# Grouped-query attention: keys and values of all groups ahead of an unrolled unit loop

**Profiler page.** The page is one execution under the profiler, slowest core; times in us unless marked ns, Lnnn a source line. Parts: engine busy times, 40 slices in busy tenths (PEclk is TensorE's granted clock), DMA queues, the critical chain, the costliest instruction groups (busy, mean ns, idle before and its releaser), DMA issues. The chain is left out here.

```text
span 2789.5 us, 53429 instructions
## 1 busy us (share of the span) xinstructions
PE 2492.5 (89%) x14664; PEld 2080.2 (75%) x14664; DVE 1888.9 (68%) x4001; ACT 1517.3 (54%) x3747; POOL 1313.9 (47%) x1354
## 2 busy tenths in 40 slices
PE   5999999589899999879996999869989899969998
PEld 2788888468778887668885676657877777858887
DVE  5788888567777777645555556657777777745555
ACT  2566666366667676533332545456767676723333
POOL 2666666256556575322323333245756566513332
PEclk8999999799999999989998798879999999979999
DMA  1000000100000000023331000000000000013332
GB/s 33 13 9 12 10 11 9 49 22 11 10 24 13 20 14 1 13 83 107 109 111 39 1 2 0 28 25 20 17 19 18 19 15 3 1 38 111 111 106 88
DMA packets 103927, 93.98 MB, mean 34 GB/s; under 512 B 12274, under 2 KB 93474, under 8 KB 103716
## 3 DMA queue, kind: packets, MB, share of 16 engines
q1 hardware_dynamic: 103716, 91.49, 10.6%
HBM read 90.14 MB, written 1.32 MB: 33 GB/s over the span
## 5 line engine op out<-in xcount | busy, mean ns | idle before, releaser
L273 POOL TENSOR_TENSOR f0g_prob<-f0g_prob,f0g_rinv 128x128 f32<-128x128 f32 (+3 forms) x256 | 218.2, 852 | 207.3 <-DVE f0g_rinv L266 207.2
L273 POOL TENSOR_TENSOR f1g_prob<-f1g_prob,f1g_rinv 128x128 f32<-128x128 f32 (+3 forms) x256 | 217.7, 850 | 207.7 <-DVE f1g_rinv L266 207.7
L260 ACT ACTIVATE f1g_prob<-f1g_S,f1g_negmax 128x128 f32<-128x128 f32 (+3 forms) x256 | 136.0, 531 | 135.3 <-DVE f1g_negmax L250 135.1
L260 ACT ACTIVATE f0g_prob<-f0g_S,f0g_negmax 128x128 f32<-128x128 f32 (+3 forms) x256 | 136.0, 531 | 135.1 <-DVE f0g_negmax L250 134.9
L1676 POOL TENSOR_TENSOR f1e_scaled<-f1e_gate,f1e_weight 128x512 f32<-128x512 f32 x66 | 85.1, 1290 | 240.2 <-ACT f1e_gate L1663 237.3
L1676 POOL TENSOR_TENSOR f0e_scaled<-f0e_gate,f0e_weight 128x512 f32<-128x512 f32 x66 | 85.1, 1290 | 240.1 <-ACT f0e_gate L1663 237.2
L273 POOL TENSOR_TENSOR a_prob<-a_prob,a_rinv 128x512 f32<-128x512 f32 x128 | 133.1, 1040 | 130.7 <-DVE a_rinv L266 127.9
L298 DVE TENSOR_TENSOR f1g_pt_lo<-f1g_T,f1g_pt_hi 128x128 fp32r<-128x128 f32 (+3 forms) x256 | 123.6, 483 | 65.8 <-ACT f1g_pt_hi L292 65.5
L298 DVE TENSOR_TENSOR f0g_pt_lo<-f0g_T,f0g_pt_hi 128x128 fp32r<-128x128 f32 (+3 forms) x256 | 123.6, 483 | 65.5 <-ACT f0g_pt_hi L292 65.2
L273 POOL TENSOR_TENSOR b_prob<-b_prob,b_rinv 128x128 f32<-128x128 f32 (+3 forms) x128 | 91.7, 719 | 136.0 <-DVE b_rinv L266 135.9
L292 ACT CAST f0g_pt_hi<-f0g_T 128x128 fp32r<-128x128 f32 (+3 forms) x256 | 109.7, 429 | 53.4 <-PE f0g_T L280 49.7
(11 more groups left out here) (425 smaller groups left out, 9753.6 us busy)
## 6 DMA issues: line engine op xcount, KB each, us to landing
f0e_weight<-w_table SPq DMA_DIRECT2D x33, 512.0 KB, 3.6
f1e_weight<-w_table SPq DMA_DIRECT2D x33, 512.0 KB, 3.6
f0g_wq_raw<-in_L_ffn_Wq SPq DMA_DIRECT2D x32, 128.0 KB, 2.3
f0g_wo_raw<-in_L_ffn_Wo SPq DMA_DIRECT2D x32, 128.0 KB, 2.1
f0m_raw<-in_L_ffn_Wg SPq DMA_DIRECT2D x32, 128.0 KB, 2.1
f0m_raw<-in_L_ffn_Wu SPq DMA_DIRECT2D x32, 128.0 KB, 2.2
f0m_raw<-in_L_ffn_Wd SPq DMA_DIRECT2D x32, 128.0 KB, 2.2
f1g_wq_raw<-in_L_ffn_Wq SPq DMA_DIRECT2D x32, 128.0 KB, 2.3
```

The costliest lines, as they stand in the source:

```text
L260: act.activation(self.prob[par][:, t, 0:self.used(t)], self.S[t % 2][:, 0:self.used(t)], ACT.Exp, bias=bias[:, n], accum_out=self.rowsum[: ...
L273: pool.tensor_tensor(part, part, self.rinv[:, n].broadcast_to([P, w]), ALU.mult).then_inc(self.normed.sem, 1)
```

**Timings so far.**

| what | value |
|---|---|
| time, median of 3 runs | 2794.26 us |
| span of the profiled execution | 2789.5 us |
| instructions | 53429 |
| TensorE matmul (PE) busy | 2492.5 us (89%) |
| VectorE (DVE) busy | 1888.9 us (68%) |
| ScalarE (ACT) busy | 1517.3 us (54%) |
| GpSimd (POOL) busy | 1313.9 us (47%) |
| mean granted TensorE clock | 0.949 of full |

**Computes.**

```python
# inside the feed-forward block: NH, KVH, HD = 32, 4, 128
h = _rmsnorm(hidden_states, ln1_w)
q = _rope((h @ Wq).reshape(B, S, NH, HD), pos)
k = _rope((h @ Wk).reshape(B, S, KVH, HD), pos)
v = (h @ Wv).reshape(B, S, KVH, HD)
k, v = jnp.repeat(k, 8, axis=2), jnp.repeat(v, 8, axis=2)
scores = jnp.einsum('bqhd,bkhd->bhqk', q, k) / jnp.sqrt(jnp.float32(HD))
scores = jnp.where(causal, scores, -1e9)
attn = jax.nn.softmax(scores, axis=-1)
o = jnp.einsum('bhqk,bkhd->bqhd', attn, v).reshape(B, S, NH * HD) @ Wo
x = hidden_states + o          # then a mixture of 32 experts
```

**Change tried.** All keys and values of the 4 groups are made ahead of the units: eight key jobs (rotated), three query jobs, and eight value jobs of 128 tokens by 512 columns, now with fp32r products in three parts. The rotation uses two pairs of temporaries there, one pair later. The unit loop is unrolled in all 64 units and keeps one query job a unit. The weights of keys, values and the first four heads' queries are split during the norm ahead of the phase, on ScalarE and GpSimd. Probabilities are stored without the upper triangle (row tile t takes 128(t+1) columns), and their buffers hold the key and value weights at the start. The weight buffer of the output projection lies in a part of hT, which the value jobs no longer read. The softmax scale is split evenly on queries and keys, so both use one pair of tables.

```diff
-GQA_UNITS = BATCH * GQA_REP
-def gqa_jobs():
-    jobs = []
-    for u in range(GQA_UNITS):
-        ahead = u + 3
-        jobs.append((u, "q", ahead % GQA_UNITS, ahead >= GQA_UNITS, "A"))
-        for at, kind, which, nxt in ((2, "k", 1, False), (4, "v", 1, False), (9, "k", 0, True), (11, "v", 0, True)):
-            if u == at:
-                jobs.append((u, kind, which, nxt, "B"))
-    return jobs
+GQA_PER = BATCH * GQA_REP
+GQA_UNITS = GQA_KV * GQA_PER
+GQA_START = [("k", 0, 0), ("q", 0), ("v", 0), ("v", 1), ("q", 1), ("v", 2), ("k", 0, 1), ("v", 3), ("q", 2), ("v", 4),
+             ("k", 1, 0), ("v", 5), ("k", 1, 1), ("v", 6), ("k", 2, 0), ("v", 7), ("s", 0), ("k", 2, 1), ("s", 1),
+             ("k", 3, 0), ("s", 2), ("k", 3, 1), ("s", 3)]
...
+    def prob_part(self, par, t, lo, hi):
+        base = P * t * (t + 1) // 2 if self.compact else SEQ * t
+        return self.prob[par][:, base + lo:base + hi]
...
+    def split_hi(self, act):
+        act.wait_ge(self.wk_in.sem, self.wk_in.at(16))
+        act.copy(self.wk_hi, self.wk_raw).then_inc(self.wk_hi_done.sem, 1)
+        self.split_wq_hi(act, 0)
+        act.wait_ge(self.wv_in.sem, self.wv_in.at(16))
+        act.copy(self.wv_hi, self.wv_raw).then_inc(self.wv_hi_done.sem, 1)
+        for n in range(1, 4):
+            self.split_wq_hi(act, n)
...
+        temps = [(spare[:, 0, :], spare[:, 1, :]), (first.prob[1][:, 0:SEQ], first.prob[1][:, SEQ:2 * SEQ])]
...
+        def temp(n):
+            return temps[n % 2 if n < N_START else 0]
+        def bank(n):
+            return (X, *acc)[n % 3] if n < N_START else X
...
+        def rotate_cos(dve, job):
+            n = nth(job)
+            dve.wait_ge(projected.sem, projected.at(n + 1))
+            dve.wait_ge(full_done.sem, full_done.at(before(n) + 1))
+            dve.tensor_tensor(temp(n)[0], bank(n)[:, :], cos[:, :], ALU.mult).then_inc(cos_done.sem, 1)
+        def rotate_swap(act, job):
+            n = nth(job)
             act.wait_ge(cos_done.sem, cos_done.at(n + 1))
+            if before(n) >= 0:
+                wait_low(act, before(n))
+            act.copy(temp(n)[1][0:64, :], bank(n)[64:128, :])
+            act.copy(temp(n)[1][64:128, :], bank(n)[0:64, :]).then_inc(x_read.sem, 1)
...
+        def values_pe(pe, t):
+            pe.wait_ge(first.wv_lo_done.sem, first.wv_lo_done.at(1))
+            pe.wait_ge(v_lo_done.sem, v_lo_done.at(t - 2))
+            toks = slice(t * P, (t + 1) * P)
             for kt in range(KT):
+                ins = split_product(pe, v_bank(t)[:, :], (c.hT_hi[:, kt, toks], c.hT_lo[:, kt, toks]),
+                                    (first.wv_hi[:, kt, :], first.wv_lo[:, kt, :]), kt == 0, kt == KT - 1)
+            ins.then_inc(v_projected.sem, 1)
...
+                for job in GQA_START:
+                    if job[0] == "v":
+                        values_pe(pe, job[1])
+                    elif job[0] == "s":
+                        scores(pe, 0, job[1])
+                    else:
+                        rotate_pe(pe, job)
+                pe.wait_ge(v_lo_done.sem, v_lo_done.at(TILES))
                 pe.wait_ge(a.cleared.sem, a.cleared.at(4))
+                pe.wait_ge(k_lo_done.sem, k_lo_done.at(len(GQA_KEYS)))
+                for U in range(GQA_UNITS):
                     for t in range(QT):
-                        if u + 1 < GQA_UNITS or not last:
-                            scores(pe, g, u + 1, t)
-                        a.turn(pe, 16 * g + u, u % 2, t)
-                        if t == 0:
-                            for job in jobs_of(u, "A", last):
-                                job_pe(pe, job, g)
+                        if U + 1 < GQA_UNITS:
+                            scores(pe, U + 1, t)
+                        a.turn(pe, U, U % 2, t)
+                        if t == 0 and ahead(U):
+                            rotate_pe(pe, made(U))
...
-                        if t == 2:
-                            for job in jobs_of(u, "B", last):
-                                job_pe(pe, job, g)
...
-            norm_phase(c, f"{name}n2", y, True, weight=column("L0_ffn_ln1_w"))
+            norm_phase(c, f"{name}n2", y, True, weight=column("L0_ffn_ln1_w"), beside=first)
```

More of the change, by code:

```diff
@@ L181, in _ @@
             def _(act):
+                if beside is not None:
+                    beside.split_hi(act)
                 act.wait_ge(shifted.sem, shifted.at(1))
@@ L215, in __init__ @@
         self.O = c.ps(ctx, f"{name}_O")
-        self.prob = [sb(f"prob{n}", [P, QT, SEQ]) for n in range(2)]
-        self.pt_hi = [sb(f"pt_hi{n}", [P, QT, SEQ], F32R) for n in range(2)]
-        self.pt_lo = [sb(f"pt_lo{n}", [P, QT, SEQ], F32R) for n in range(2)]
+        if shared is not None:
+            self.prob, self.pt_hi, self.pt_lo = shared.prob, shared.pt_hi, shared.pt_lo
+        else:
+            self.prob = [sb(f"prob{n}", [P, QT * SEQ]) for n in range(2)]
+            self.pt_hi = [sb(f"pt_hi{n}", [P, QT * SEQ], F32R) for n in range(2)]
+            self.pt_lo = [sb(f"pt_lo{n}", [P, QT * SEQ], F32R) for n in range(2)]
+        self.step = PT_STEP if self.compact else SEQ
         self.negmax = sb("negmax", [P, 2 * QT])
@@ L927, in __init__ @@
         self.tables, self.wk_in, self.wv_in = sem("tables"), sem("wk_in"), sem("wv_in")
[L928 to L932, removed]
+        self.wq_in = [sem(f"wq_in{n}") for n in range(4)]
+        self.wk_hi_done, self.wk_lo_done = sem("wk_hi_done"), sem("wk_lo_done")
@@ new lines, in split_lo @@
+    def split_lo(self, pool):
+        pool.wait_ge(self.wk_hi_done.sem, self.wk_hi_done.at(1))
+        pool.tensor_tensor(self.wk_lo, self.wk_raw, self.wk_hi.bitcast(F32), ALU.subtract).then_inc(self.wk_lo_done.sem, 1)
+        self.split_wq_lo(pool, 0)
+        pool.wait_ge(self.wv_hi_done.sem, self.wv_hi_done.at(1))
+        pool.tensor_tensor(self.wv_lo, self.wv_raw, self.wv_hi.bitcast(F32), ALU.subtract).then_inc(self.wv_lo_done.sem, 1)
+        for n in range(1, 4):
+            self.split_wq_lo(pool, n)
@@ L947, in gqa_phase @@
 def gqa_phase(c, name, y, first):
     nc = c.nc
[L955 to L969, removed]
+    N_START = len(GQA_ROTATED)
@@ L978, in gqa_phase @@
-        wq_raw, wo_raw, wk_raw, wv_raw = first.wq_raw, first.wo_raw, first.wk_raw, first.wv_raw
-        wq_hi, wq_lo = sb("wq_hi", [P, GQA_REP, KT, P], F32R), sb("wq_lo", [P, GQA_REP, KT, P], F32R)
+        cos, sin, eye16, mask16 = first.cos, first.sin, first.eye16, first.mask16
+        tables, wq_lo_done = first.tables, first.wq_lo_done
+        spare = c.hT[:, :, :].rearrange("p k t -> p (k t)").rearrange("p (n m) -> p n m", m=SEQ)
+        wo_raw = [spare[:, 2 + n // 2, n % 2 * HID:(n % 2 + 1) * HID] for n in range(4)]
@@ L994, in gqa_phase @@
[L994 to L1029, removed]
-            else:
-                pe.wait_ge(wv_in.sem, wv_in.at(16 * (gg + 1)))
-                for t in range(QT):
-                    tok = which * SEQ + t * P
-                    for kt in range(KT):
-                        ins = pe.matmul(out[:, t * P:(t + 1) * P], c.hT[:, kt, tok:tok + P], wv_raw[:, kt, :],
-                                        start=kt == 0, stop=kt == KT - 1, skip_group_check=True)
-                ins.then_inc(projected.sem, 1)
-                return
-            toks = slice(half * SEQ, half * SEQ + SEQ)
@@ new lines, in gqa_phase, with nth, before, wait_low @@
+        out_done, flushed = sem("out_done"), sem("flushed")
+        def nth(job):
+            return GQA_ROTATED.index(job) if job in GQA_ROTATED else N_START + job[1] - 3
+        def before(n):
+            return n - 2 if n < N_START else n - 1
+        def temp(n):
+            return temps[n % 2 if n < N_START else 0]
+        def bank(n):
+            return (X, *acc)[n % 3] if n < N_START else X
+        def wait_low(eng, n):
+            job = GQA_ROTATED[n] if n < N_START else ("q", n - N_START + 3)
+            if job[0] == "k":
+                eng.wait_ge(k_lo_done.sem, k_lo_done.at(GQA_KEYS.index(job) + 1))
+            else:
+                eng.wait_ge(q_lo_done.sem, q_lo_done.at(job[1] + 1))
@@ new lines, in place, with rotate_pe @@
+        def place(job, hi):
+            if job[0] == "k":
+                return (k_hi if hi else k_lo)[:, job[1], job[2] * SEQ:(job[2] + 1) * SEQ]
+            return (q_hi if hi else q_lo)[job[1] % 4][:, :]
+        def rotate_pe(pe, job):
+            n = nth(job)
+            pe.wait_ge(x_read.sem, x_read.at(n - 2 if n < N_START else n))
+            if job[0] == "k":
+                pe.wait_ge(first.wk_lo_done.sem, first.wk_lo_done.at(1))
+                cols = slice(job[1] * P, (job[1] + 1) * P)
+                w = [(first.wk_hi[:, kt, cols], first.wk_lo[:, kt, cols]) for kt in range(KT)]
+                b = job[2]
+            else:
+                g, u = divmod(job[1], GQA_PER)
+                b, h = divmod(u, GQA_REP)
+                pe.wait_ge(wq_lo_done.sem, wq_lo_done.at(GQA_REP * g + h + 1))
```

(189 more changed lines are left out.)

424 lines of the change are left out of this document (138 added, 286 removed).

**Estimate beforehand.** The prediction took TensorE to bound the grouped-query phase. Per phase 22 (matmuls) + 13 (bank X waits) + 3 (unrolling) - 10 (lead-in) = 28 us, 56 us for two phases: 2738 us, range 2700 to 2778.

**After the run.** Change in run time: -2.2%.

The kernel after the change takes 2731.11 us (median of 4 runs, 2729.84 to 2732.35) against 2794.72 us for the kernel before (4 runs, 2793.14 to 2795.41): ratio 0.9775, 95% interval 0.9761 to 0.9789. That is 63.6 us less.

A forecast was written before the change was run, and what follows sets the result against it.

The forecast's parts named there:

- the gain in the loop: Unit loop of a phase: 22 us of matmuls, 13 us of bank X waits and 3 us of loop turns saved.
- the loss in the lead-in: Jobs made ahead of the units: 38 us against some 28 before, so 10 us lost a phase.
- the pricing of a job as TensorE's work plus a part of its waits for bank X: Seven key and seven value jobs leaving a phase's loop: 22 us of matmuls and 13 us of waits credited.
- the reading that TensorE, busy 75.26 of 80 us, bounds the phase: Grouped-query phase, 620 to 700 us: no other engine passes 61.17 us, so work taken from the loop is largely on the path.
- Unrolling: Unit loop: three loop turns removed in a phase, an estimated 3 us saved.
- two temporaries limit the overlap: Lead-in: TensorE needs 27 us, other engines about as much each; with limited overlap it was put at 38 us.
- The feared case of rotations one after the other: Lead-in: eleven rotations at about 6 us each add 40 us a phase; with returning stalls 2825 us; slower had chance 0.06.
- Storing without the triangle: Probabilities in the units: storage changes addresses, not sizes of instructions, so no gain or loss.

**Why the prediction was right, and which terms were not.**

- The main cause of the measured gain is that the key and value jobs left the unit loops. Taking 24 of the 28 jobs out of the old kernel, unrolled, made it 86.5 us faster (2778.03 to 2691.55 us), 3.6 us a job. The traces show where: the six long units of a group (10.7 to 13.1 us, in a third group whose 16 units took 154.4 us before and take 135.6 us after) hold such a job or stand beside one; a unit with only a query job is as long as it was, 8.1 to 8.5 us before and 8.3 us after.

- The forecast of 2738 us against 2731.11 us came out of two terms that were both too small. It put the gain in the loop at 38 us a phase and the loss in the lead-in, the jobs ahead of the units, at 10 us. Measured are 54.6 us (600.9 to 546.3 us from the first transposition to the last) and 23.5 us (26.6 to 50.1 us from the first key matmul to the first transposition). That the net of the two, forecast at 28 us a phase, came to 31 us is luck: errors of 17 and 14 us nearly cancelled.

- The step that failed in the loop is the pricing of a job as TensorE's work plus a part of its waits for bank X, 22 + 13 us for 14 jobs, 2.5 us each. A job cost 3.6 us, and taking TensorE's part of it away gave back only 0.4 us. With each job cut to one matmul, an estimated 37 us of TensorE work less in the program, the old kernel unrolled gained only 6.9 us: waits for X rose from 21.5 to 38.1 us a phase. With neither matmuls nor bank X, the jobs' copies, sums and splits still in place, it gained 11 us over 28 jobs; with the key's sum behind the next maximum on VectorE, all work kept, 12 us. So the jobs' work on VectorE, ScalarE and GpSimd is enough to keep nearly all of the cost: with nothing of the jobs left on TensorE, 16 units took 149.7 us, against 150.8 us with the whole jobs and 136.2 us without them. In the traces this work stands ahead of maxima and exponentials in these engines' order (one exponential waited 2.96 us for such a maximum, and TensorE's next scores 0.93 us for an exponential). No run left only the matmuls and the bank, so whether they alone would cost as much stays open, as does how the cost is shared between the three engines.

- Hence the reading that TensorE, busy 75.26 of 80 us, bounds the phase was only half true: it fits units with a query job alone, where TensorE has no idle time (20.00 of 20 us late in the phase, before and after), not those beside a key or value job. The Trainium skill (Perfetto Trace Analysis, Identifying the Most-Contended Engine) says that the busy share of matmuls is no good measure of how near TensorE is to its limit, because pipelined matmuls look shorter in a trace. The run with one matmul for a job agrees that the share misleads, though for another cause, the waits: of an estimated 37 us of work 6.9 us came back.

- Unrolling was estimated at 3 us a phase, 6 us in all. With the loop unrolled and nothing else changed the kernel took 2778.03 us, 15.0 us less. The trace shows about 2 us at each turn, and 0.1 to 0.3 us in several other units.

- The lead-in was put at 38 us; it takes 50.1 us. The step that failed is its pace: the prediction said that two temporaries limit the overlap, but gave that no price. The 11 rotations go at 3.9 us each for the most part, since ScalarE's copy waits for a pair of temporaries to come free, while TensorE's matmuls for one take 1.4 us and all its work there was done 10 us before the units began. With a third pair the pace was 2.7 us and the kernel took some 10 us less (2720.49 us, its ratio to the kernel before 0.9738 against 0.9775); the rest is by the trace GpSimd, which makes a sine product, a low part and a normalisation in turn (1.26 to 1.48 us each) without a gap up to the end. The feared case of rotations one after the other, 6 us each, did not come: two ran at a time.

- Not in the forecast: in the early units TensorE waits four times, 9.6 us in the first phase and 9.5 us in the second, for the split of the query weights of heads 4 to 7, which the change does in the units and not in the norm. It lies inside the 546.3 us of the units.

- The sum by the runs: 15.0 us for unrolling, 28 jobs at 3.6 us (an estimate from 24, and from two runs 5.6 us apart) 101 us, less 47 us for two lead-ins, 69 us; measured 63.6 us. The waits for query weights go the right way and are larger than the difference: with them the sum is 50 us, so it is closed to some 14 us only.

- Storing without the triangle was put at nothing. No run has it alone; the exponential takes 531 ns as before and the normalisation 834 against 852 ns. The old kernel without the jobs, with the old storage, needs 136.2 us for 16 units against 135.6 us, which leaves little for it.

**What to carry to other kernels.**

Price a side job in a tight pipeline by the length of the units that hold it against units that don't, in the same trace: here 3.6 us by experiment and 3.8 us by the units of the unrolled kernel ((150.8 - 135.6) / 4), where TensorE's work said 1.6 us. A job that every engine runs in its own fixed order can cost nearly as much without its matmuls as with them: here taking 28 jobs off TensorE returned 11 us, taking 24 of them away whole 86.5 us. A batch of such jobs ahead of the loop costs its chain divided by the number of buffer pairs (3.9 us a rotation with two, 2.7 with three), not its matmuls, until one engine is busy throughout, as GpSimd was here with three pairs; so count the temporaries first.

**What the runs showed of the hardware.**

Some VectorE instructions that read only SBUF became longer while GpSimd worked. In the norm ahead of the phase, eight products took 5.15 us with GpSimd splitting weights beside them, against 2.19 us before (527.26 to 529.45); a sum of the rotation took 1.77 us under a GpSimd subtraction, against 0.69 us without one; a product that reads PSUM kept 0.69 us beside a GpSimd product, and the norm's statistics, which read SBUF, kept 0.41 us each beside a GpSimd subtraction (523.63 to 525.99). VectorE, and then GpSimd over the same times, in the kernel after:

```profile
527.20 5.15 DVE L162 TENSOR_SCALAR f0n_xn<-f_y,f0n_rstd 128x256 f32<-128x256 f32 x8
...
551.32 0.69 DVE L1091 TENSOR_TENSOR f0g_prob<-f0g_X,f0g_cos 128x512 f32<-128x512 f32 x1 [0.83 <-PE f0g_X L55]
...
559.85 1.77 DVE L1110 TENSOR_TENSOR hT<-hT 128x512 f32<-128x512 f32 x1 [1.47 <-POOL hT L1104]
```

```profile
526.62 2.35 POOL L991 TENSOR_TENSOR f0g_pt_lo<-f0g_prob,f0g_pt_hi 128x1024 fp32r<-128x1024 f32 x1
...
550.58 1.30 POOL L1104 TENSOR_TENSOR hT<-hT,f0g_sin 128x512 f32<-128x512 f32 x1 [1.61 <-ACT hT L1099]
...
559.77 1.29 POOL L1122 TENSOR_TENSOR f0g_k_lo<-f0g_prob,f0g_k_hi 128x512 fp32r<-128x512 f32 x1
```

The sum of 559.85 us ends at 561.62, 0.56 us after GpSimd's subtraction (559.77 + 1.29 = 561.06), as if it had stood still until then. The Trainium skill (SBUF — State Buffer, Who interferes with whom) says that some forms of VectorE instructions, among them those with two SBUF inputs beside a GpSimd instruction that reads SBUF, share a port pair with GpSimd under an exclusive lock, so that the one issued later waits until the other is done. The trace agrees for this sum; no run took the overlap away. The norm as a whole lost little by it: from its first statistics to the first key matmul it takes 23.4 us (515.57 to 538.95) against 22.9 us (514.63 to 537.54), since the weight splits ahead of the first key job are no longer behind it.
